# A graph layer: the edge rows of the second step fetched into the place of the hidden layer's output, ahead of the branch

### What does this kernel compute?

```python
sums = segment_sum(edge_attr, col, num_segments=n)
cnt = segment_sum(ones((n_edges, 1)), col, num_segments=n)
e_aggr = sums / maximum(cnt, 1.0)
h = concatenate([x, e_aggr, u[batch]], axis=1) @ W1 + b1
mu = mean(h, axis=0)
var = mean((h - mu) ** 2, axis=0)
h = relu((h - mu) * rsqrt(var + BN_EPS) * gamma + beta)
return _layernorm(x + (h @ W2 + b2), axis=-1)
```

### What does the change do?

The edge rows of the second step get a place of their own, `ring_1`, the first columns of `hT`. Their four fetches are issued ahead of the branch, behind those of the first step, each with its own semaphore `s_ahead`; the first node block `x_blk` is fetched after the second of them. When TensorE has done with a part of the first step, SyncE refills `ring` with that part of the third step. In the second step TensorE reads `ring_1`, and no edge rows are fetched while it runs; the node block that was fetched amid those parts is fetched by itself ahead of the loop. The waits on `s_edge` count one refill less.

```diff
@@ -199,6 +199,7 @@
         s_w = sem("s_w")
         s_vec = sem("s_vec")
         s_edge = [sem(f"s_edge{k}") for k in range(len(PARTS))]
+        s_ahead = [sem(f"s_ahead{k}") for k in range(len(PARTS))]
         s_x = sem("s_x")
         s_xl = sem("s_xl")
         s_const = sem("s_const")
@@ -278,6 +279,10 @@
 
         ring_s = [[ring[:, j, s * R:(s + 1) * R] for s in range(SLOTS)] for j in range(GPB)]
 
+
+        ring_1 = hT[:, :, :].rearrange("p j n -> p (j n)")[:, 0:GPB * SLOTS * R].rearrange("p (g e) -> p g e", g=GPB)
+        ring_1s = [[ring_1[:, j, s * R:(s + 1) * R] for s in range(SLOTS)] for j in range(GPB)]
+
         free = ring[:, :, :].rearrange("p g e -> p (g e)")
         rT = [free[:, k * 2 * NPB:(k + 1) * 2 * NPB].rearrange("p (j n) -> p j n", j=2) for k in range(YS)]
         free = free[:, YS * 2 * NPB:]
@@ -309,6 +314,10 @@
                 src = edge_g[:, ds(step * GPB + a, z - a), :]
                 sp.dma_start(ring[:, a:z, :], src).then_inc(s_edge[k], 16)
 
+            def load_ahead(k):
+                a, z = PARTS[k]
+                sp.dma_start(ring_1[:, a:z, :], edge_g[:, GPB + a:GPB + z, :]).then_inc(s_ahead[k], 16)
+
             def load_rest():
                 src = edge_g[:, STEP_GROUPS:STEP_GROUPS + REST, :]
                 sp.dma_start(ring[:, 0:REST, :], src).then_inc(s_edge[0], 16)
@@ -319,11 +328,15 @@
                 sp.wait_ge(s_turned, d)
                 sp.dma_start(x_blk[:, :, :], x_g[:, ds(d, 1), :, :].rearrange("p b q f -> p (b q) f")).then_inc(s_x, 16)
 
+            def load_first_x():
+                sp.dma_start(x_blk[:, :, :], x_g[:, 0, :, :]).then_inc(s_x, 16)
+
             for k in range(1, len(PARTS)):
                 load_part(k, 0)
-
-            def load_first_x():
-                sp.dma_start(x_blk[:, :, :], x_g[:, 0, :, :]).then_inc(s_x, 16)
+            for k in range(len(PARTS)):
+                load_ahead(k)
+                if k == 1:
+                    load_first_x()
 
             def load_last_x():
                 sp.dma_start(xT_end[:, :], xt[:, (NB - 1) * NPB:N]).then_inc(s_xl, 16)
@@ -334,24 +347,24 @@
                 for k, (a, z) in enumerate(PARTS):
 
                     sp.wait_ge(s_seg, b * GPB + z)
-                    if not last:
+                    if isinstance(b, int) and b == 0:
+                        load_part(k, 2)
+                    elif not last:
                         load_part(k, b + 1)
                     elif k == 0:
                         load_rest()
                     if x_too and k == 2:
                         load_x(b)
-                    if isinstance(b, int) and b == 0 and k == 0:
-                        load_first_x()
 
             fl = on_flag(sp)
             with sp.If(fl == 0):
                 next_step(0, False, False)
-                with sp.Fori(1, NB - 1) as b:
+                load_x(1)
+                with sp.Fori(2, NB - 1) as b:
                     next_step(b, True, False)
                 load_last_x()
                 next_step(NB - 1, True, True)
             with sp.Else():
-                load_first_x()
                 load_last_x()
                 with sp.Fori(0, NB + 1) as k:
                     with sp.Fori(0, NB) as b:
@@ -604,14 +617,14 @@
                       start=True, stop=True).then_inc(s_rows, 1)
             warm_up(4)
 
-            def group(b, j):
+            def group(b, j, rows=ring_s):
 
                 pe.wait_ge(s_oh, b * GPB + j + 1)
                 pe.wait_ge(s_acc, b * GPB + earlier_user(j) + 1 + GPB)
                 for s in range(SLOTS):
                     streamed = onehot[:, j, s * W:s * W + WM]
                     for a, z, at in HALVES:
-                        ins = pe.matmul(seg[BANKS[j]][at:at + z - a, 0:WM], ring_s[j][s][:, a:z], streamed,
+                        ins = pe.matmul(seg[BANKS[j]][at:at + z - a, 0:WM], rows[j][s][:, a:z], streamed,
                                         start=s == 0, stop=s == SLOTS - 1)
                 ins.then_inc(s_seg, 1)
 
@@ -680,10 +693,13 @@
                 for j in range(0 if dense else EARLY, GPB):
                     if j in starts:
 
-                        pe.wait_ge(s_edge[starts[j]], 16 * b + 16)
+                        if dense and not visit:
+                            pe.wait_ge(s_ahead[starts[j]], 16)
+                        else:
+                            pe.wait_ge(s_edge[starts[j]], 16 * b if dense else 16)
                     if not dense and j == BANKS.index(4):
                         pe.wait_ge(s_dloc, 2)
-                    group(b, j)
+                    group(b, j, ring_1s if dense and not visit else ring_s)
                     if not dense:
                         if j == 12:
                             transpose_vectors()
@@ -753,7 +769,7 @@
                 with pe.Fori(2, NB) as b:
                     step(b, True, True)
 
-                pe.wait_ge(s_edge[0], 16 * NB + 16)
+                pe.wait_ge(s_edge[0], 16 * NB)
                 for j in range(REST):
                     group(NB, j)
 
@@ -763,6 +779,8 @@
             with pe.Else():
 
                 pe.wait_ge(s_dloc, 2)
+                for k in range(len(PARTS)):
+                    pe.wait_ge(s_ahead[k], 16)
                 transpose_vectors()
                 hidden_of_u()
 
```

### What does the profiler show before the change?

One profiled execution on the slowest core, in us unless ns is written; L12 is line 12 of the kernel. 1 busy time (PEld: TensorE's weight loads), 2 busy tenths in 40 slices (PEclk: granted clock), 3 DMA queues, 4 the chain that ended last, 5 costly groups with the idle time before them and its releaser, 6 DMA issues.

```text
span 195.7 us, 9872 instructions
## 1 busy us (share of the span) xinstructions
PE 174.8 (89%) x3728; PEld 133.9 (68%) x3728; DVE 144.5 (74%) x492; ACT 95.6 (49%) x251; POOL 72.5 (37%) x75
## 2 busy tenths in 40 slices
PE   4977585899999999999999999999999998999840
PEld 1546585849778695958779595967868547998730
DVE  3659548778887888788787888788876374776781
ACT  3000062352745447173745537174643438999951
POOL 8800005344080714426090624417083300444550
PEclk9999969999999999999999999999999999999997
DMA  5999869995979999897989989997942000123332
GB/s 177 391 311 307 295 190 347 332 368 177 391 247 393 323 320 376 278 353 254 386 283 364 359 274 328 332 381 237 397 164 62 0 0 0 55 107 149 124 142 92
DMA packets 32465, 49.25 MB, mean 252 GB/s; under 512 B 1470, under 2 KB 29241, under 8 KB 32442
## 3 DMA queue, kind: packets, MB, share of 16 engines
q1 hardware_dynamic: 30896, 47.42, 70.3%
q10 hardware_dynamic: 1546, 1.54, 2.5%
HBM read 45.76 MB, written 3.20 MB: 250 GB/s over the span
## 4 chain that ended last, share of the span: by engine, by line
PE 74%; DVE 9%; issue 7%; ACT 4%; DMA 1%; DVEq 1%; ACTq 1%; SPq 0%
PE seg L614 40%; PE ps_h L647 11%; PE ps_h L652 10%; PE seg L706 6%; PE ps_h L669 3%; DVE onehot L841 2%; ACT ring L551 2%; DVE acc L964 2%; PE ps_h L587 2%; DMA low<-in_lowest 1%; ACT ring L559 1%; DVE stats L946 1%; DVE y L1090 1%; PE seg L603 1%; DVEq L953 0%
## 5 line engine op out<-in xcount | busy, mean ns | idle before, releaser
L614 PEld LDWEIGHTS seg<-onehot,ring 128*48 128x48 f32 (+1 forms) x3328 | 82.6, 126 | 20.9 <-issue 19.2
L614 PE MATMUL seg<-onehot,ring 128*48 128x52 f32 (+1 forms) x3328 | 87.8, 213 | 8.1 <-DVE acc L964 5.3
L964 DVE TENSOR_TENSOR acc<-acc,seg 113x40 f32 x208 | 40.4, 194 | 26.4 <-PE seg L614 16.9
L494 ACT ACTIVATE cnt_rows<-acc 17x512 f32 (+1 forms) x44 | 27.6, 627 | 52.9 <-DVE acc L964 52.5
L419 POOL TENSOR_TENSOR x_mid<-x_blk,x_mean 128x512 f32<-128x512 f32 x12 | 12.5, 1039 | 87.2 <-ACT x_junk L480 87.2
L841 DVE TENSOR_TENSOR onehot<-ps_ft,dloc 128x640 f32<-128x640 f32 (+1 forms) x60 | 41.1, 717 | 0.0
L706 PE MATMUL seg<-w2c,ring 128*128 128x128 f32 (+1 forms) x196 | 24.6, 280 | 2.4 <-ACT ring L551 1.8
L706 PEld LDWEIGHTS seg<-w2c,ring 128*128 128x128 f32 (+1 forms) x196 | 22.7, 191 | 4.7 <-issue 2.8
L431 POOL TENSOR_TENSOR meanT<-acc,inv_rows 113x512 f32<-113x512 f32 x11 | 23.4, 2127 | 2.9 <-DVE inv_rows L940 2.6
L487 ACT ACTIVATE hT<-ps_h,hb 128x512 f32 (+1 forms) x23 | 15.8, 688 | 15.3 <-PE ps_h L652 15.3
L647 PE MATMUL ps_h<-xT,w1x 128*128 128x512 f32 x44 | 21.7, 616 | 0.0
(11 more groups left out here) (107 smaller groups left out, 114.6 us busy)
## 6 DMA issues: line engine op xcount, KB each, us to landing
ring<-in_edge SPq DMA_DIRECT2D x37, 776.0 KB, 5.8
ring<-in_edge SPq DMA_DIRECT2D x11, 970.0 KB, 6.1
x_blk<-in_x SPq DMA_DIRECT2D x12, 256.0 KB, 4.2
out<-xc SPq DMA_DIRECT2D x11, 256.0 KB, 2.0
ring<-in_edge ACTq DMA_DIRECT2D x1, 970.0 KB, 5.3
dcols<-in_dst_cols SPq DMA_DIRECT2D x1, 408.0 KB, 5.3
xT_end<-in_xt SPq DMA_DIRECT2D x1, 309.0 KB
out<-xc SPq DMA_DIRECT2D x2, 128.0 KB, 2.9
```

What stands on the lines that cost most here:

```text
L494: ins = act.activation(cnt_rows[k:k + TC + 1, :], acc[CNT - TC:FP, ds(d * NPB, NPB)], ACT.Identity)
L614: ins = pe.matmul(seg[BANKS[j]][at:at + z - a, 0:WM], ring_s[j][s][:, a:z], streamed, start=s == 0, stop=s == SLOTS - 1)
L964: ins = dve.tensor_tensor(window, window, seg[BANKS[j]][0:FP, 0:W], ALU.add)
```

### What were the times without the change?

| what | value |
|---|---|
| median of 3 runs | 197.67 us (197.06 to 201.29) |
| the profiled execution | 197.55 us, span 195.7 us |
| PE busy | 174.8 us, 89% of the span |
| DVE busy | 144.5 us, 74% |
| ACT busy | 95.6 us, 49% |
| chain that ended last | PE 74%, DVE 9%, issue 7%, ACT 4%, DMA 1% |
| edge fetches of 776 KB, issue to landing (median) | 5.8 us |
| edge fetches of 970 KB, issue to landing (median) | 6.1 us |

### Did it help?

The edit cost 1.6% of the run time.

The changed kernel takes 200.76 us (median of 4 runs, 200.16 to 201.03) against 197.65 us before: 1.0163 times as long, 95% interval 1.0128 to 1.0199. Ratios here are of means of the runs in the usual, fast state, so one run of the kernel before at 201.29 us is left out; in each experiment the kernel before was run again beside it. Its profiled execution has a span of 199.0 us, 3.3 us more than the 195.7 before. The forecast, 197.6 us within 195.0 to 200.0, missed: the time rose past the upper end.

A forecast was written before the change was run, and what follows sets the result against it. It held that edge-row transfers are off TensorE's path, its second-step gaps being an instruction pause and a wait for VectorE's addition. Hence 197.67 plus 0 to 0.5 us for added transfers; it expected 197.6 us, range 195.0 to 200.0.

The forecast's parts named there:

- no edge row ends a wait of TensorE: Once the loop runs, TensorE has no gap that an edge row ends; the change can act only in steps one and two.
- the rows of the second step would be in before 21 us: Second step's fetches: some 3.3 MB move from about 14 to 26 us to before 21 us, off the path.
- the 1.97 us gap in the second step: Second step, behind the piece of 54 records: mid-group, where no semaphore is waited for, so read as a pause for instructions.
- the change does not shorten this pause: Second step: the 1.97 us pause for instructions stays; if it closed and the clock held, 194.3 us, the best case.
- the added transfers cost a few tenths at most: While engines branch and fetch code and weights land: added transfers cost 0 to 0.5 us on top of 197.67.
- the strongest way to slower: Deeper backlog delays branch code fetch and 23.36 us pause 1 to 2 us each, weights hold VectorE: 201 us; over 2% slower 0.09.
- The clock: Granted clock of 0.66 in 25 to 30 us, said to follow a stretch with TensorE busy 2.31 of 5 us.
- The forecast's price of 3.2 us for the 123 records: Behind the second step's pause: 123 records of 4.67 us would cost 123 x 26 ns = 3.2 us if the clock held.

### Why was the prediction wrong?

The main cause of the 3.1 us: the rows of the second step, queued ahead of the branch, delay a 16 KB packet of TensorE's own instructions. In the kernel before, that packet started near 14.7 us, in a microsecond in which the transfers ran at 50 GB/s, and TensorE paused 0.26 us in the middle of group 11 of the first step. With the change it started near 18.1 us, amid transfers at 385 GB/s, and TensorE paused 2.92 us after the same 127 records behind the branch. From the first group behind the branch to the first hidden-layer matmul the kernel then took 29.54 us instead of 26.82. With the rows in the new place but fetched at the old times, the pause was 0.18 us and the time 198.38 us (1.0046 times before, 0.9998 to 1.0094); with only the early fetches kept, it was 2.93 us and the time 199.64 us (1.0128 times, 1.0047 to 1.0209).

Point by point:

- **That no edge row ends a wait of TensorE, so that there is nothing to gain.** Right. In the kernel before, no gap of TensorE behind the branch in the first two steps was put down to a transfer of edge rows, and the change gained nothing from having them earlier.
- **That the rows of the second step would be in before 21 us.** Wrong: their first part landed at 17.7 us instead of 19.5 (13.7 us behind its issue at 4.02, and 5.5 behind 14.04), but the last at 25.9 instead of 27.2 (14.1 us behind 11.8, and 4.7 behind 22.5). Fetches issued some 10 us earlier brought the rows less than 2 us earlier: the transfers of the kernel before already ran at 374 to 405 GB/s from 16 to 23 us, so the change had only a short gap ahead of them to fill.
- **That the 1.97 us gap in the second step is a pause for instructions, since it stands in the middle of a group.** Right, and shown: with the whole change and 64 instructions put in right behind the branch, the two pauses behind the first moved by 31 records of the groups, from after 246 and 370 records to after 215 and 339. From the first of the changed kernel's three pauses to the second, and on to the third, it is 124 matmul records, each with its weight load, so about 250 instructions. The Trainium skill, "Runtime: NRT & Kernel Launch", section "Instruction fetch mechanics", has each engine's code fetched in pages of 16 KiB, 256 instructions, by a DMA queue of its own while the page before is executed, and calls the cost of crossing to the next one mostly hidden. The traces agree on the size (about 250 instructions from pause to pause, packets of 16 KB). On the cost they agree for the first pause where the packet met few transfers, with 0.18 to 0.26 us; with the queue full it was 2.92 us, and the measurement decides.
- **That the change does not shorten this pause.** Wrong in the number: it shrank from 1.97 to 0.36 us. That is no gain, since TensorE only came to that place later and more slowly; both kernels waited for the packet. Nor is this pause a fixed price: in the kernel before, its packet started near 22.7 us, 5.3 us after the code had gone on behind the first pause, with the refills of `ring` moving at 391 GB/s from 17 to 23 us. With only the early fetches kept, the transfers were down to 234 GB/s from 23 to 24 us and 48 in the next microsecond, the packet started near 23.5 us, 2.4 us after the code had gone on, and TensorE ran 162 records without a break where the pause had been. So this pause too seems to hang on the transfers; no run changes them for it alone, and the clock was low there.
- **That the added transfers cost a few tenths at most, 0 to 0.5 us, while the engines branch and fetch their code and the weights land.** This is the step that failed. I had put the pause down to instructions, but took its length as given, and did not look for when the packets ran. The transfer queues of the kernel before show it: one 16 KB instruction packet between 14 and 15 us, just in the gap between the rows of the first step and those of the second. The change fills exactly that gap. The term was 2.7 us (2.92 instead of 0.26), not 0 to 0.5.
- **That the strongest way to slower is a backlog that delays the code fetch at the branch and the pause in the second step by 1 to 2 us each and holds VectorE up by the weights, giving 201 us.** Its first part is what came true, and cost 2.66 us. The later pause shrank instead of growing, and VectorE took up the weights at 17.55 us instead of 17.02, without a wait for a transfer, as much later as the first group behind the branch (0.54 us); that 201 lies so near to 200.76 us is partly luck. I gave slower by over 2% a chance of 0.09 and ended the range at 200.0; a rival whose trigger can be read in the trace should have moved the centre.
- **The clock.** Behind the pause the granted clock was 0.50 to 0.51 from 20 to 30 us, after 18 to 20 us without any TensorE work; before, it was 1.00 and then 0.66 over the same stretch. At the lower level the 119 records up to the next pause took from 20.59 to 27.63 us, 7.04 us, where they took 5.97 (17.39 to 23.36, with waits for VectorE among them). This 1.07 us, a VectorE instruction that took 1.11 instead of 0.31 us, and 0.31 us more from there to the hidden layer are given back, but for 0.06 us, by the shorter second pause (1.61 us) and a shorter following stretch (0.51 us); the 2.66 us of the first pause are what stays. In both kernels that VectorE instruction ended 0.03 us after a GpSimd addition that ran beside it; that it waited for it is not shown. The forecast's price of 3.2 us for the 123 records behind the second pause at the full clock was sound: with the rows fetched at the old times, 124 records took 3.05 us there at a granted clock of 1.00.

How far the packet waits: its start fell 4.1 us behind the first group with all of the second step queued, but the transfers ran on without a break to about 32 us, so it does not wait for the whole backlog. The Trainium skill, "DMA: Bandwidth & Descriptors", section "Queues, rings and completion order", has each engine take turns between its queues by whole packets, which it puts at 9 to 17 descriptors as a rule and 64 at most. An estimate from that page's counts with this kernel's 1552-byte rows (4 slots of 97 floats) and 385/16 = 24 GB/s for one engine is 0.6 to 1.1 us for a packet, and 4.1 us for the largest; the 2.8 us that were added lie between, and no run here shows which it was.

What stays open: the total of the kernels with part of the change. From the first group behind the branch to the hidden layer, the kernel with the rows in the new place but fetched at the old times took 27.58 us, 0.76 more than before, without the long pause (its profile has two later gaps marked "issue", of 0.74 and 1.52 us, that the kernel before does not have); with only the early fetches it was 28.99 us and with the change 29.54. So in these single profiles some of the 2.72 us appears without the early fetches too. Early refills without early fetches had no long pause in group 11 and still took 199.81 us, with rows 1.60 us late in the second step and a pause for instructions of 1.54 us there. With one part of four fetched ahead, the pause was 0.18 us as well, and the four times spread from 198.8 to 201.6 us. So the pause is shown by its presence and absence in the traces, and its part of the total only by the sum of the rows; the medians of those kernels alone do not single it out.

### What carries over to other kernels?

Before data are moved earlier, look up in the queues by short stretches where the instruction packets run, and keep the transfers shallow there. A gap marked "issue" in the middle of an accumulation group is a sign of such a packet: look for one that starts 2.2 to 2.8 us ahead of its end, and count the records between two gaps (124 here) to find the next. An earlier issue is not an earlier landing where the transfers already run without a gap.

### What did the runs show of the hardware?

- A packet of 16 KB of instructions took 1.0 to 1.2 us of one DMA engine (6.5% and 7.5% of 16 engines for 1 us), and TensorE went on 2.2 to 2.8 us after it had started, amid transfers at 50 GB/s as at 385.
- Two kernels that do and fetch the same up to the branch came to the first group behind it at 14.29 and 15.02 us in their profiled executions: the start varied by 0.7 us, so parts of a run are best measured from the branch.
